# The bank with the low-rank product takes its last contraction slice one slice earlier

**Profile.** How to read it: one execution, slowest core, us unless ns; L and a number is a source line. 1 busy time by engine, 2 the same in 40 slices (tenths; PEclk the granted TensorE clock), 3 DMA queues, 4 the chain that set the end, 5 groups by cost and what they waited for, 6 DMA issues and landing times.

```text
span 1174.0 us, 18459 instructions
## 1 busy us (share of the span) xinstructions
PE 1145.0 (98%) x6800; PEld 1027.2 (88%) x6800; DVE 686.0 (58%) x1206; ACT 409.8 (35%) x1181; POOL 206.9 (18%) x133
## 2 busy tenths in 40 slices
PE   8999999999999999999988999999999999999998
PEld 8999998888888888888878999788888788888886
DVE  5222218888788888888894334323136766666664
ACT  5212124554555544555563333111123222222221
POOL 0000114444433343333452000100000000000000
PEclk9999999999999999999999999999999999999999
DMA  7111032111111111111042214563561333322212
GB/s 255 37 37 54 9 102 72 54 46 45 45 55 52 45 45 54 45 45 36 18 165 86 61 36 144 144 200 105 162 179 51 111 108 108 108 108 93 82 60 90
DMA packets 84374, 98.34 MB, mean 84 GB/s; under 512 B 6626, under 2 KB 66914, under 8 KB 84322
## 3 DMA queue, kind: packets, MB, share of 16 engines
q1 hardware_dynamic: 84322, 97.64, 25.6%
HBM read 72.45 MB, written 25.17 MB: 83 GB/s over the span
## 4 chain that ended last, share of the span: by engine, by line
PE 92%; DVE 4%; DMA 2%; ACT 1%; issue 1%; POOL 1%; SPq 0%; DVEq 0%; POOLq 0%
PE psum L1025 23%; PE psum L1661 14%; PE psum L389 13%; PE psum L1969 12%; PE psum L1401 9%; PE psum L2030 4%; PE psum L1087 4%; PE psum L1949 4%; PE psum L1057 4%; PE psum L1072 2%; PE psum L1044 1%; PE psum L1104 1%; DVE low L895 1%; DMA raw<-x_t_scratch 1%; PE psum L2016 0%
## 5 line engine op out<-in xcount | busy, mean ns | idle before, releaser
L1025 PE MATMUL psum<-p_h,c_high_low 128*128 128x512 f32 (+1 forms) x768 | 196.4, 359 | 0.5 <-DVE qkv L981 0.5
L1025 PEld LDWEIGHTS psum<-p_h,c_high_low 128*128 128x128 f32 x768 | 133.5, 188 | 13.3 <-issue 0.7
L389 PE MATMUL psum<-c_high_low,w_h 128*128 128x256 f32 x768 | 135.3, 286 | 5.1 <-ACT w_h L499 5.1
L1661 PE MATMUL psum<-ring,rows 128*128 128x512 f32 x528 | 123.7, 392 | 1.2 <-DVE t_plain L1377 1.2
L389 PEld LDWEIGHTS psum<-c_high_low,w_h 128*128 128x128 f32 x768 | 117.3, 195 | 5.3 <-issue 5.3
L1661 PEld LDWEIGHTS psum<-ring,rows 128*128 128x128 f32 x528 | 98.8, 188 | 24.0 <-DVE t_plain L1377 2.5
L1401 PE MATMUL psum<-chunk,rows 128*128 128x384 f32 (+1 forms) x576 | 108.1, 343 | 4.8 <-DVE rows L1271 2.4
L1401 PEld LDWEIGHTS psum<-chunk,rows 128*128 128x128 f32 x576 | 102.2, 190 | 5.4 <-issue 5.4
L1025 PE MATMUL psum<-p_l,c_high_low 128*128 128x512 f32 (+1 forms) x384 | 104.3, 366 | 0.0
L389 PE MATMUL psum<-c_high_low,w_l 128*128 128x256 f32 x384 | 100.3, 286 | 0.0
L819 POOL TENSOR_TENSOR prob<-prob,sinv 128x1024 f32<-128x1024 f32 x32 | 62.0, 1937 | 125.2 <-DVE sinv L888 125.2
(11 more groups left out here) (180 smaller groups left out, 2265.1 us busy)
## 6 DMA issues: line engine op xcount, KB each, us to landing
ring_plain<-in_x_t SPq DMA_DIRECT2D x32, 256.0 KB, 2.6
attn_scratch<-ring_plain SPq DMA_DIRECT2D x16, 512.0 KB, 2.7
ring_plain<-attn_scratch SPq DMA_DIRECT2D x32, 256.0 KB, 4.1
raw<-x_t_scratch SPq DMA_DIRECT2D x16, 512.0 KB, 4.1
rest<-in_b_base SPq DMA_DIRECT2D x16, 512.0 KB, 4.2
out<-rest SPq DMA_DIRECT2D x16, 512.0 KB, 2.7
ring_plain<-in_wqkv_t SPq DMA_DIRECT2D x11, 512.0 KB, 4.4
a_raw<-in_lora_a SPq DMA_DIRECT2D x32, 128.0 KB, 2.1
```

Of the source, the lines that this page charges most:

```text
L389: mm = pe.matmul(to, stationary, moving, start=start and n == 0, stop=k == KT - 1 and n == len(passes) - 1, skip_group_check=True)
L1025: mm = pe.matmul(to, sx[:, k, :], moving(w, n, k), start=first, stop=False, skip_group_check=True)
L1661: mm = pe.matmul(self.psum[:, self.BANK_OF[i], :], w[:, cols], s, start=m == 0 and p == 0, stop=m == KT - 1 and p == 2, skip_group_check=True)
```

**Old kernel.**

- median of 3 runs: 1177.81 us
- the profiled execution: 1175.81 us, span 1174.0 us
- PE (matmul) busy: 1145.0 us, 98%
- PEld (weight load) busy: 1027.2 us, 88%
- DVE busy: 686.0 us, 58%
- ACT busy: 409.8 us, 35%
- POOL busy: 206.9 us, 18%
- chain that ended last, PE's share: 92%
- of it, line 1025 (`project`): 23%

**Computes.**

```python
# x: (32, 64, 1024); labeler_index: (32,)
base  = einsum('bsi,oi->bso', x, W)                       # 1024 x 1024
low   = einsum('bsi,bir->bsr', x, lora_A[labeler_index])  # rank 32, one A for each sequence
h     = base + einsum('bsr,or->bso', low, lora_B_w) * 0.5
qkv   = h @ w_qkv.T + b_qkv                               # 1536 columns: 32 heads, 8 key/value heads of 32
q, k, v = split(qkv); q, k = rope(q), rope(k)
scores  = where(causal, q @ k.T / sqrt(32), -1e20)
attn    = softmax(scores) @ v
x = x + attn @ w_o.T + b_o
x = x + ffn(cond2(x))                                     # later stages, not touched
```

**Patch.** Slice 7 (the last) of bank 3 is no longer done at the head of slice 7, but inside slice 6. In slice 6, part 1, behind the four banks' second pass, TensorE does bank 3's third pass of slice 6 and then all three passes of bank 3 for slice 7; part 2 of slice 6 and the three parts of slice 7 then have banks 0 to 2 alone. The transpose of the low-rank product keeps its place in the code, at the end of part 0 of slice 7. The number of matmuls and their sizes are the same. In the first unit, the wait for the folded weights ahead of slice 6 asks for one tile more.

```diff
             every = range(len(PASSES))
             if k == 0:
-                return [[(n, p) for n in pieces for p in every] for pieces in ((0,), (1,), (2, 3))]
-            if k < KT - 1:
-                return [[(n, p) for n in range(4)] for p in every]
-            rest = [[(n, p) for n in range(3)] for p in every]
-            return [[(3, p) for p in every] + rest[0]] + rest[1:]
+                return [[(k, n, p) for n in pieces for p in every] for pieces in ((0,), (1,), (2, 3))]
+            out = [[(k, n, p) for n in range(4 if k < KT - 1 else 3)] for p in every]
+            if k == KT - 2:
+                out[1] += [out[2].pop()] + [(KT - 1, 3, p) for p in every]
+            return out
...
-                pe.wait_ge(fold1.out_low, (fold1.chunks - 1) * fold1.TILES + max(k + 1, 2 * fold1.GROUP))
-            for n, p in parts(k)[part]:
-                first = k == 0 and p == 0
+                pe.wait_ge(fold1.out_low, (fold1.chunks - 1) * fold1.TILES + max(min(k + 2, KT) if k == KT - 2 else k + 1, 2 * fold1.GROUP))
+            for kk, n, p in parts(k)[part]:
+                first = kk == 0 and p == 0
...
-                mm = pe.matmul(to, sx[:, k, :], moving(w, n, k), start=first, stop=False, skip_group_check=True)
-                if k == KT - 1 and n == 3 and p == len(PASSES) - 1:
+                mm = pe.matmul(to, sx[:, kk, :], moving(w, n, kk), start=first, stop=False, skip_group_check=True)
+                if kk == KT - 1 and n == 3 and p == len(PASSES) - 1:
                     mm.then_inc(low_done, 1)
```

**Estimate beforehand.** The prediction took the attention stage to be bound by TensorE, with stops for late side products. 15 x 0.34 = 5.1 us plus perhaps 0.3 us gave 1177.8 - 5.3 = 1172.5 us; it predicted 1172.6 us, range 1170.6 to 1175.8 us.

**Effect.** The edit hardly moved the run time (-0.48%).

The changed kernel took 1170.47 us (median of 6 runs, 1170.10 to 1173.02), the kernel before, in runs taken beside it, 1177.97 us. The ratio is 0.9952 with a 95% interval of 0.9937 to 0.9968: faster by 0.5%. The two medians alone lie 7.5 us apart, which would be 0.9936; this text goes by the ratio. A second set of runs gave 0.9962 (0.9947 to 0.9976). One run of the kernel before took 6411 us; it is left out of the ratio. The profiled execution took 1171.26 us with a span of 1169.4 us, 4.6 us under the span before.

A forecast was written before the change was run, and what follows sets the result against it.

The forecast's parts named there:

- TensorE stops twice near the end of a unit: Attention unit's end: the transpose waits for DVE's copies, 0.2 us; the closing product's weight load waits 0.34 us for `lows`.
- DVE's idle 0.42 us ahead of the copies bounds their shift: Before the transpose: bank 3's signal comes roughly 0.6 us earlier, of which DVE can take 0.42 us, its idle time.
- The closing product can move up by only 0.34 us, since `lows` stands behind a row sum on DVE that waits for ACT's exponentials: Unit's end: the sum starts at 530.89, not before 530.51 when the exponentials end; sum, `lows` and closing product gain about 0.34 us.
- Fifteen units at 0.34 us and 0.3 us for the first: Attention stage: 15 of 16 units have a score step beside them, giving 5.1 us; the first unit perhaps 0.3 us more.
- The later stages hand the gain through: Behind the attention stage: the later stages are TensorE-bound too and should pass the gain on, 1177.8 to 1172.5 us.
- Later waits will outweigh the saving: Next unit's transposes and bank reuse: new waits on POOL and DVE exceed the saving by 0.2 us a unit, 1181 us; chance 0.03.

**Why the prediction was right.**

**The cause.** Before the change TensorE reached the transpose of the low-rank product before DVE had copied its operand. The copies cannot start before bank 3 is complete, and only three matmuls stood between the two. The change finishes bank 3 three matmuls earlier. That takes 0.34 us off each of the units 3 to 15 (counted from 0), about as much off unit 0, 0.1 us off unit 2 and nothing off unit 1. It is shown by a run: with the changed order of matmuls but the completion signal given three matmuls later, the kernel took 1178.0 us beside 1177.8 us and its units lasted 27.62 us, as before the change (27.63 us); with the signal early they last 27.29 us. The six matmuls ahead of the transpose and the stop together took 1.52 us with the late signal and 1.18 us with the early one.

**TensorE stops twice near the end of a unit: right.** The list of waits shows only 0.2 us for the first stop. From starts it is 0.34 us: three matmuls and the stop took 0.93 us before, and six matmuls take 1.18 us after, without a stop. The Trainium skill, Perfetto Trace Analysis, section Optimization Strategy, says to find the gaps between slices on the engine and then the semaphore that ends them; here the listed wait gave who ended the gap, and the starts gave its size.

**DVE's idle 0.42 us ahead of the copies bounds their shift: right.** The idle time is gone, and the copies now start 0.04 us behind DVE's reciprocal.

**The closing product can move up by only 0.34 us, since `lows` stands behind a row sum on DVE that waits for ACT's exponentials: right in the figure, and the chain is real.** (The closing product is the one with `pb` that ends a unit.) In one unit of the changed kernel the exponentials end at 527.88, the copies at 527.84 and the sum starts at 527.91, so the two bounds meet. With the row sum left out of the changed kernel `lows` came 1.40 us behind the copies in place of 1.91 us, and the closing product no longer waited. And with only the transpose moved three matmuls later in the old order, the wait of the transpose vanished but the time did not fall (1179.7 us beside 1177.8 us): the stop reappeared ahead of the closing product. That is why removing the listed 0.2 us by itself would have been no gain. The gain needed the copies, and so the sum and `lows` behind them, to move.

**Fifteen units at 0.34 us and 0.3 us for the first: the size of one unit held, the count missed.** The two terms make 5.4 us; the forecast wrote 5.3 us. Unit 1 gave nothing: the step into it is 25.72 us before and 25.75 us after. It has the scores beside it but no values, TensorE waits 1.8 us at the transpose in both kernels, and what ends that wait there is DVE, late behind the exponentials, not the bank. Unit 2 gave 0.1 us: DVE idled 0.32 us ahead of the copies there though the bank was done, for a cause that stays open. In unit 0, 0.37 us came back (from its first matmul to `lows` 17.34 us before, 16.97 and 16.96 us in two profiles of the changed kernel). Units 3 to 15 gave 4.5 us, so the mechanism gave 5.0 us in all.

**The granted clock inside the attention stage: not in the forecast.** In both profiles of the changed kernel it fell for some three microseconds at the turn from unit 1 to unit 2 and cost 1.5 to 1.6 us there. With it the attention stage came out only 3.4 us shorter in the profiles (429.9 us before, 426.5 us after). The two sets of timed runs gave ratios of 0.9952 and 0.9962, which mean 5.7 and 4.5 us of 1177.8 us, with intervals of 3.8 to 7.4 and 2.8 to 6.2 us. Both hold 5.0 us; 3.4 us lies in the second alone. Whether the clock fell in every timed run, or other stretches gave back what it cost, is not known. So the closeness of the total to the forecast is in part luck: two units too many were counted and the clock was left out, and the runs are too scattered to tell 5.0 from 5.3 us (the medians of the two sets, 1170.5 and 1173.6 us, are of the same program).

**The later stages hand the gain through: not contradicted, and not shown to a microsecond.** From unit 15 to the end it is 586.6 us before and 585.7 and 586.3 us in the two profiles of the changed kernel, but 588.6 us with the same order and the late signal, so this stretch scatters by more than it could have lost.

**Later waits will outweigh the saving: did not happen.** In the repeating units no wait of TensorE grew by more than 0.02 us. The first one to come up is near, though. With the row sum between the copies and `lows` left out as well, weight loads waited up to 0.3 us for `pt_l`, the low part of the transposed probabilities, and of the 0.2 us a unit that this was to give only 0.11 us stayed (27.18 us in place of 27.29 us).

**What to carry to other kernels.**

When TensorE waits for a short side product, move the matmuls that complete its operand ahead of work that doesn't feed it, rather than the consumer behind more work: here the first took 0.34 us off a unit, the second added 0.12 us. Before counting the gain, follow the in-order engine in the middle, here DVE, to what stands in front of and behind the moved instruction; its idle time (0.42 us) and the next outside release (ACT's end) are the two bounds. And measure the repeating unit: its length told 27.29 from 27.62 and 27.18 us, where whole runs scattered by several microseconds.

**What the runs showed of the hardware.**

The granted clock fell to half speed while TensorE was busy again, some 2 us after the end of a stop of 1.8 us. The stretches of the changed kernel around unit 1's stop follow (us from the start; length; busy us of TensorE, of its weight loads, of DVE, ACT and POOL, each with its count of instructions; the next figure is the granted clock):

```profile
197.00:199.00 2.00, 0.34 (x2) 0.36 (x3) 1.38 (x5) 1.73 (x9) 0.85 (x1) 1.00 0.00 0
199.00:201.00 2.00, 1.76 (x8) 1.23 (x7) 1.52 (x3) 1.43 (x3) 2.00 (x2) 0.88 0.00 0
201.00:203.00 2.00, 2.00 (x11) 1.91 (x10) 1.84 (x3) 0.00 (x0) 2.00 (x3) 0.50 0.00 0
203.00:205.00 2.00, 2.00 (x9) 1.72 (x8) 0.37 (x2) 1.33 (x2) 1.39 (x1) 0.77 0.42 137
205.00:207.00 2.00, 2.00 (x17) 1.97 (x16) 2.00 (x3) 0.00 (x0) 0.00 (x0) 1.00 0.47 133
```

The same stretches of the kernel before:

```profile
197.00:199.00 2.00, 0.41 (x3) 0.10 (x1) 1.64 (x4) 2.00 (x13) 0.29 (x1) 1.00 0.00 0
199.00:201.00 2.00, 1.54 (x8) 1.12 (x8) 1.69 (x4) 1.31 (x4) 2.00 (x2) 1.00 0.00 0
201.00:203.00 2.00, 2.00 (x14) 1.88 (x15) 1.60 (x4) 0.61 (x2) 2.00 (x2) 1.00 0.00 0
```

TensorE was nearly idle from 197 to 199 us in both (0.34 and 0.41 us busy of 2 us). After it the clock went to 0.50, which is 1.2 GHz, in one kernel only, and eight transposes of a unit took 1.91 us in place of 1.03 us. The Trainium skill, TensorE: Matmul & The Clock Gate, Part 1, names two rates of the array, half and full; the 0.50 and 1.00 here agree. The drop showed in both profiles of the changed kernel and in none of the other four, among them the one with the same order and the late signal and the one with the early signal and the row sum left out; the stop in both was the same 1.80 us. Whether the changed kernel always draws it, or two profiles met it by chance, stays open. Where it came, the stretch from unit 1's closing product to the second group of transposes took 6.88 and 6.77 us in place of 5.28 us, and the whole step 29.02 and 29.03 us in place of 27.62 us.
